# Decoder layer on eight cores: two head groups prepared in the prologue with their term rows spread by matmuls, the other groups and the second half prepared inside attention jobs 0 to 5

### What does this kernel compute?

```python
# 16 heads of 16 channels; scores are computed in f32 quality
x = x + self_attention(_layernorm(x), Wq, Wk, Wv, Wo)     # causal, ALiBi bias, softmax
x = x + cross_attention(_layernorm(x), ctx, ctx)          # no mask, no projections
x = x + _L0_ffn_ref(_layernorm(x), w_gate, w_up, w_down)  # silu(gate) * up, integer weights

def _L0_attn_ref(x, Wq, Wk, Wv, Wo):
    q, k, v = (proj(Wq), proj(Wk), proj(Wv))
    scores = jnp.einsum('bhqd,bhkd->bhqk', q, k) * scale
    bias = -slopes[:, None, None] * jnp.where(causal, dist, 0.0)
    scores = jnp.where(causal[None, None], scores + bias[None], -jnp.inf)
    attn = jax.nn.softmax(scores, axis=-1)
    out = jnp.einsum('bhqk,bhkd->bhqd', attn, v)
    return out.transpose(0, 2, 1, 3).reshape(B, T, D) @ Wo.T
```

### What was edited?

Only job groups 0 and 1 of the first half (heads 0 to 7) are now prepared in the prologue, from a small projection that holds the queries and keys of one group side by side. Their term rows are no longer written by DMA: matmuls with a 0/1 tile (`pick_rows`) spread the parts to 96 rows in PSUM, and ScalarE and VectorE copy these to lq and lk. The maxima of jobs 0 and 1 are added to the scores by a further matmul (`pick_head` with mT) instead of by rows sent by DMA. Heads 8 to 15 of the first half ("far", 0) are projected in the prologue too, and their rows still go by DMA. The projections q, k and v of the second half, the maxima of job 1 and the preparation of the cross keys move into the steps of jobs 0 to 5. Of the 32 constant rows per tile five are loaded (three of the ramp, two for the maxima) instead of all, and the matmuls read only the rows they need. The number of maxima hosted by each step is set anew.

```diff
-    WARM_UP = (22, 10, 8)
+    WARM_UP = 30
     MAX_AHEAD = 3
+    EARLY = 2
+    BY_PRODUCT = 2
 
     Q_TERMS, K_TERMS = (0, 0, 0, 1, 1, 2), (0, 1, 2, 0, 1, 0)
...
-    MAX_ROW = {S: SPARE, X: SPARE + 2}
+
+    RAMP_ROWS, MAX_ROWS = slice(SPARE, SPARE + 3), slice(SPARE + 3, SPARE + 5)
+    ALL_ROWS = MAX_ROWS.stop
+    UNSHIFTED_ROWS = {S: RAMP_ROWS.stop, X: SPARE}
 
 
...
 
-    FILLS = [(j, i) for j in range(2, NJ) for i in range(len(max_fills(j)))]
-    BESIDE_STEP = ["42", "44", "33", "23", "2211", "2202", "1042", "3232", "3231", "2031", "1123", "2313", "2320", "4130", "1100", "0000"]
+    FILLS = [(j, i) for j in range(1, NJ) for i in range(len(max_fills(j)))]
+    BESIDE_STEP = ["30", "33", "00", "44", "3322"] + ["2222"] * 9 + ["2220", "0000"]
     MT_LAG = 1
     HOSTED, MT_STEP = {}, {}
...
-    BEFORE = [("xt", 0), ("q", 0), ("k", 0), ("xt", 1), ("v", 0), ("q", 1), ("k", 1)]
-    FIRST = [("mt", 0), ("kx", 0), ("v", 1), ("kx", 1), ("mt", 1)]
+    FIRST = [("v", 0), ("xt", 1), ("mt", 0)]
 
     SIDE_AT = {
+        "k": [(0, 0)],
+        "q": [(0, 1)],
+        "v": [(1, 1)],
+        "kx": [(4, 0), (4, 2)],
         "ot": [(1, 1), (3, 0), (3, 1), (4, 0), (5, 1), (6, 1), (7, 1), (8, 0), (9, 2), (10, 0), (11, 2), (12, 1), (13, 1), (14, 1), (15, 1)],
-        "vx": [(3, 0)],
-        "wc": [(4, 0), (4, 2), (5, 2), (6, 1), (7, 0), (8, 0)],
-        "wf": [(4, 1), (5, 1), (5, 3), (6, 2), (7, 1), (8, 1)],
+        "vx": [(5, 1), (5, 3), (6, 0), (6, 2)],
...
-    LOAD_STEP = {(3, 1): 1, (6, 3): 2}
+    LOAD_STEP = {(2, 1): 1, (3, 1): 2}
...
+        w_first = w_stage[2][:, 0:2 * KC * D].rearrange("p (t k n) -> p t k n", t=2, k=KC)
+
+        def early_columns(t, g):
+            src = (Wq, Wk)[t][:, :, :].rearrange("p k (c s) -> p k c s", s=NH // 2)[:, :, :, 2 * g:2 * g + 2]
+            return w_first[:, t, :, 64 * g:64 * g + 64].rearrange("p k (c s) -> p k c s", s=2), src
+
+        def later_columns(t, k):
+            src = (Wq, Wk)[t][:, k, :].rearrange("p (m d s) -> p d s m", m=KC, d=HD)[:, :, 2 * EARLY:, :]
+            return w_first[:, t, k, 64 * EARLY:].rearrange("p (d s m) -> p d s m", d=HD, m=KC), src
...
+        SPLITS = [("far", 0), ("g", 0), ("k", 1), ("q", 1), ("far", 1), ("far", 2), ("q2", 0), ("q2", 1)]
...
+        ROWS_BY_ACT = [(0, 0), (0, 2), (1, 0), (1, 1)]
...
-                sp.dma_start(LQ[SPARE:128, :, cols], lq_rows[:, :, cols]).then_inc(s_lq_rows[b], 16)
-                sp.dma_start(LK[S][SPARE:128, :, cols], lk_self_rows[:, :, cols]).then_inc(s_lk_rows[S][b], 16)
+            def load_rows(to, row, src, at, signal):
+                sp.dma_start(to[row, :, :], src[at, :, :]).then_inc(signal, 16)
...
-            load_x(0)
-            load_x(1)
+                sp.dma_start(LQ[MAX_ROWS, GH * g:GH * g + GH, half_cols(b)],
+                             mT[j % MAX_AHEAD][0:2 * GH, :]).then_inc(s_mrow[j % MAX_AHEAD], 16)
+
+            sp.dma_start(rows[:, 0, :], x[0:128, :]).then_inc(s_x[0], 16)
             load_w(Wq, wq, s_w[0])
             load_w(Wk, wk, s_w[1])
-            load_rows(0)
+            sp.dma_start(rows[:, HT:NT, :], x[half_cols(1), :].rearrange("(c p) d -> p c d", p=128)).then_inc(s_x[2], 16)
+            load_rows(LQ, RAMP_ROWS, lq_rows, slice(4, 7), s_self_rows)
+            load_rows(LK[S], RAMP_ROWS, lk_self_rows, slice(4, 7), s_self_rows)
             load_w(Wv, wv, s_w[2])
-            load_rows(1)
-            for item, part in (("q", 0), 0), (("k", 0), 0), (("k", 0), 1):
-                send_part(sp, item, part)
+            load_rows(LK[S], MAX_ROWS, lk_self_rows, slice(0, 2), s_self_rows)
+            for part in (0, 1):
+                for of_keys in (False, True):
+                    send_part(sp, ("far", 0), part, of_keys)
             sp.dma_start(ctx_in[:, :, :], ctx.rearrange("(c p) d -> p c d", p=128)).then_inc(s_ctx, 16)
             load_ffn(0)
-            for item, part in (("q", 1), 0), (("q", 1), 1), (("q", 1), 2), (("k", 1), 0):
-                send_part(sp, item, part)
-            send_maxima(0)
-            for part in (1, 2):
-                send_part(sp, ("k", 1), part)
-            send_maxima(1)
-            load_w(Wo, wo, s_wo_in)
-            sp.dma_start(LK[X][SPARE:128, :, :], lk_cross_rows).then_inc(s_lk_rows[X], 16)
...
+                    if item[0] in ("q", "k", "q2"):
                         send_parts(sp, item)
-                if step == (2, 0):
-                    for m in range(KC):
-                        send_parts(sp, ("kx", m))
+                    if item[0] == "kx":
+                        send_parts(sp, ("far", item[1] + 1))
+                if step == (3, 0):
+                    load_w(Wo, wo, s_wo_in)
+                    load_rows(LK[X], RAMP_ROWS, lk_cross_rows, slice(4, 7), s_cross_rows)
+                    load_rows(LK[X], MAX_ROWS, lk_cross_rows, slice(2, 4), s_cross_rows)
                 if step in LOAD_STEP:
                     load_ffn(LOAD_STEP[step])
...
+            def group_projection(g):
+                at = 2 + g
+                side_banks[at].take((s_g_rest, g + 1))
+                for k in range(KC):
+                    for t in range(2):
+                        last = nc.tensor.matmul(side_ps[at][64 * t:64 * t + 64, 0:HALF], w_first[:, t, k, 64 * g:64 * g + 64], xT[:, k, half_cols(0)],
+                                                start=k == 0, stop=k == KC - 1)
+                last.then_inc(s_g_ps, 1)
+            def far_projection(t):
+                for k in range(KC):
+                    last = nc.tensor.matmul(pv_ps[:, HALF * t:HALF * t + HALF], w_first[:, t, k, 64 * EARLY:], xT[:, k, half_cols(0)],
+                                            start=k == 0, stop=k == KC - 1)
+                if t:
+                    last.then_inc(s_far_ps, 1)
+            def spread(g):
+                banks = [(side_banks[0], side_ps[0]), (side_banks[1], side_ps[1]), (score_banks[0], score_ps[0]), (score_banks[1], score_ps[1])]
+                for n, (bank, _) in enumerate(banks):
+                    bank.take((s_rows_dve, 2 * g + n // 2 + 1) if rows_by_dve(g, n) else (s_rows_act, ROWS_BY_ACT.index((g, n)) + 1))
+                for part in range(3):
+                    if part == 0:
+                        pe.wait_ge(s_pick[1], 6)
+                        pe.wait_ge(s_pick[2], 8)
+                    pe.wait_ge((s_g_hi, s_g_mid, s_g_lo)[part], g + 1)
+                    for n, (_, ps) in enumerate(banks):
+                        t, pair = n % 2, n // 2
+                        own = slice(64 * t, 64 * t + 64)
+                        for c in range(2):
+                            last = nc.tensor.matmul(ps[0:SPARE, HALF * c:HALF * c + HALF],
+                                                    pick_rows[own, part, 2 * pair + c, :, :].rearrange("p d i -> p (d i)"),
+                                                    group_parts(g)[own, part, :], start=part == c == 0, stop=part == 2 and c == 1)
+                        if part == 2:
+                            last.then_inc(s_rows_ps, 1)
...
+                by_product = j < BY_PRODUCT
+                rows_used = UNSHIFTED_ROWS[u] if by_product else ALL_ROWS
+                heads, more = score_fills(j, kt)[i], by_product or diagonal(j, kt)
+                of = [slice(wd * c, wd * c + wd) for c in range(len(heads))]
+                for c, h in enumerate(heads):
+                    last = nc.tensor.matmul(score_ps[n % RING][:, of[c]], LK[u][0:rows_used, GH * g + h, 128 * kt:128 * kt + 128],
+                                            LQ[0:rows_used, GH * g + h, q0:q0 + wd], start=c == 0 or not more, stop=not more)
+                if diagonal(j, kt):
+                    for c, h in enumerate(heads):
+                        last = nc.tensor.matmul(score_ps[n % RING][:, wd * c:wd * c + 128], ident_b[:, :], later[:, :],
+                                                start=False, stop=not by_product and h == heads[-1])
+                if by_product:
+
+                    pe.wait_ge(s_mt, j + 1)
+                    for c, h in enumerate(heads):
+                        last = nc.tensor.matmul(score_ps[n % RING][:, of[c]], pick_head[:, h, :],
+                                                mT[j % MAX_AHEAD][:, q0 - HALF * b:q0 - HALF * b + wd], start=False, stop=h == heads[-1])
                 last.then_inc(s_score, 1)
...
-            keep_warm(WARM_UP[0])
-            for item in BEFORE:
-                side_work(item)
-            keep_warm(WARM_UP[1])
+            keep_warm(WARM_UP)
+            pe.wait_ge(s_ln[0], HT)
+            for m in range(KC):
+                side_banks[m].take(((s_xt, s_xt_dve)[m], 1))
+                transposes(side_ps[m], ln, half_tiles(0), m).then_inc(s_xt_ps, 1)
+            pe.wait_ge(s_w_first[0], 6)
+            pe.wait_ge(s_xt, 1)
+            pe.wait_ge(s_xt_dve, 1)
+            for g in range(EARLY):
+                group_projection(g)
```

(181 more changed lines are left out.)

231 lines of the change are left out of this document (135 added, 96 removed), and 2 rows, old and new, of the table SIDE_AT.

### What does the profiler show before the change?

The page is one execution under the profiler, slowest core; times in us unless marked ns, Lnnn a source line. Parts: engine busy times, 40 slices in busy tenths (PEclk is TensorE's granted clock), DMA queues, the critical chain, the costliest instruction groups (busy, mean ns, idle before and its releaser), DMA issues.

```text
span 179.8 us, 3420 instructions; the slowest of 8 cores (162.9 to 179.8 us)
## 1 busy us (share of the span) xinstructions
PE 160.8 (89%) x1203; PEld 96.2 (54%) x1217; DVE 113.7 (63%) x315; ACT 102.3 (57%) x209; POOL 45.7 (25%) x91
## 2 busy tenths in 40 slices
PE   6778849899989999999999989999999999869991
PEld 6567738645535654444454543343345475259981
DVE  1473448399875587597976695778985533164551
ACT  2131203665498389866675867976945767621450
POOL 1438101533000432544006011010210214330260
PEclk9998875888888888888888888888888888886799
DMA  5799999470376105250000060000000000000002
GB/s 155 164 189 206 214 304 195 98 176 6 83 203 180 68 1 131 53 171 1 4 1 0 12 168 3 2 5 0 3 0 5 0 1 0 4 0 29 29 4 66
DMA packets 17027, 13.17 MB, mean 73 GB/s; under 512 B 1104, under 2 KB 16336, under 8 KB 16976
## 3 DMA queue, kind: packets, MB, share of 16 engines
q1 hardware_dynamic: 16816, 12.39, 29.4%
q0 software_dynamic: 192, 0.52, 1.4%
HBM read 6.03 MB, written 0.52 MB: 36 GB/s over the span
## 4 chain that ended last, share of the span: by engine, by line
PE 66%; ACT 8%; DVE 7%; DMA 6%; issue 5%; SPq 2%; POOL 2%; POOLq 0%; DVEq 0%; ACTq 0%
PE pv_ps L703 16%; PE score_ps L687 14%; PE max_ps L678 14%; DMA lk_self<-parts_k 5%; PE side L595 4%; ACT probs L873 3%; PE side L518 3%; PE side L561 2%; PE score_ps L691 2%; DVE mx L926 2%; PE side L579 2%; PE side L570 2%; DMA rows<-x_dram 2%; POOL hid_lo L444 2%; SPq L309 1%
## 5 line engine op out<-in xcount | busy, mean ns | idle before, releaser
L873 ACT ACTIVATE probs<-score_ps 128x512 f32<-128x512 f32 x104 | 56.7, 593 | 22.5 <-PE score_ps L687 12.7
L926 DVE TENSOR_REDUCE mx<-max_ps 128x1 f32<-128x512 f32 x64 | 41.9, 686 | 10.2 <-PE max_ps L678 9.0
L934 DVE CUSTOM_DVE_ANT_0 max_scratch<-max_ps,max_mask 128x128 bf16<-128x128 f32 (+3 forms) x64 | 28.4, 488 | 13.1 <-PE max_ps L678 12.6
L703 PE MATMUL pv_ps<-probs,v_cross 128*32 128x256 f32 x256 | 23.5, 445 | 0.5 <-ACT probs L873 0.3
L687 PE MATMUL score_ps<-lq,lk_cross 128*128 128x256 bf16 x128 | 22.8, 306 | 0.6 <-ACT probs L873 0.4
L678 PE MATMUL max_ps<-lk_cross,lq 128*128 128x512 bf16 x55 | 22.1, 437 | 0.5 <-DVE mx L926 0.4
L687 PE MATMUL score_ps<-lq,lk_self 128*128 128x256 bf16 (+1 forms) x96 | 18.1, 283 | 0.8 <-ACT probs L873 0.7
L417 POOL CAST mxp<-mx 128x8 bf16<-128x8 f32 x16 | 3.0, 189 | 62.1 <-DVE mx L934 36.4
L678 PE MATMUL max_ps<-lk_self,lq 128*128 128x128 bf16 (+3 forms) x59 | 14.6, 333 | 3.9 <-DMA lk_self<-parts_k 2.3
L687 PEld LDWEIGHTS score_ps<-lq,lk_cross 128*128 128x128 bf16 x128 | 12.5, 106 | 7.4 <-issue 3.1
L703 PE MATMUL pv_ps<-probs,v_self 128*32 128x256 f32 (+1 forms) x192 | 15.5, 401 | 0.0
(11 more groups left out here) (135 smaller groups left out, 260.4 us busy)
## 6 DMA issues: line engine op xcount, KB each, us to landing
lq<-parts_q SPq DMA_DIRECT2D x21, 128.0 KB, 2.5
lk_cross<-w_stage SPq DMA_DIRECT2D x12, 128.0 KB, 2.4
lk_self<-parts_k SPq DMA_DIRECT2D x11, 128.0 KB, 6.3
w_stage<-w_gate_dram SPq DMA_DIRECT2D x1, 768.0 KB, 10.9
w_stage<-w_up_dram SPq DMA_DIRECT2D x1, 768.0 KB, 5.1
w_stage<-w_down_dram SPq DMA_DIRECT2D x1, 768.0 KB, 5.3
rows<-x_dram SPq DMA_DIRECT2D x2, 256.0 KB, 3.3
lq<-lq_rows_dram SPq DMA_DIRECT2D x2, 256.0 KB, 9.3
```

The source lines that it names most:

```text
L703: last = nc.tensor.matmul(pv_ps[at:at + 32, HALF - wd:HALF], V[u][:, kt, NH // 2 * m + 2 * g + par, :], P[STEP_NO[j, kt] % P_RING][:, KC * ...
L873: nc.scalar.activation(P[n % P_RING][:, heads[0]:heads[-1] + 1, 0:wd], score_ps[e % RING][:, 0:len(heads) * wd].rearrange("p (h c) -> p h ...
L926: nc.vector.tensor_reduce(mx[j % MAX_AHEAD][:, r - HT * b, heads[0]:heads[0] + 1], ps[:, 0:keys], AX.X, ALU.max).then_inc(s_max, 1)
L934: last = nc.vector.tensor_tensor_reduce(max_scratch[n % 2][:, of], ps[:, of], max_mask[:, T - keys:T], 1.0, -3e38, ALU.add, ALU.max, mx[j ...
```

### How long did it take before?

| | |
|---|---|
| median of 3 runs | 183.3 us (182.48 to 183.59) |
| the profiled execution's own time | 183.62 us |
| its span (slowest core, core 2) | 179.8 us |
| spans of the eight cores | 162.9 to 179.8 us |
| mean granted clock, cores 2 and 3 | 0.822 and 0.826 |
| mean granted clock, the other six | 0.960 to 0.979 |
| TensorE busy | 160.8 us (89% of the span) |
| VectorE, ScalarE, GpSimd busy | 113.7, 102.3, 45.7 us |

### What was expected?

TensorE was taken to bound the kernel from the first score on: about 12 us of earlier start, less 11.1 us of work moved behind it, plus about 1 us from evenness, won some 2 us: 181.3 us, range 177.0 to 185.8 us.

### What happened to the run time?

Change in run time: +20.7%.

The changed kernel takes 220.95 us (219.9 to 229.59, ten runs) against 183.49 us before (182.48 to 184.67, ten runs); the ratio is 1.2067, with a 95% interval of 1.2013 to 1.212. In the profile of before, and by the times in all ten of its runs, at least two cores stay at a granted clock of some 0.81 for most of the span, the profile of the changed kernel has no such core, and a later set of 13 runs of the kernel before, ten of them without such a core, has a median of 172.35 us. Against that the change costs 48.6 us, and not the 37.5 us between the two medians above.

The account below looks back on a forecast made before the run.

Parts of the forecast that it names:

- is spread more evenly and the stretch waits less on VectorE and DMA: Hosted work beside the steps after the first score: more even spreading may gain about 1 us more.
- The start: Prologue up to job 0: first score near 21.5 us instead of 33.34 us, saving about 12 us.
- the two spreadings: Prologue: matmuls spreading the term rows of two groups, 24 of 256 columns per group, 3.1 us each.
- the copies: Prologue: copies after the first group's spreading matmuls, about 1.2 us.
- the balance: Whole kernel: earlier start against TensorE work moved behind it; with about 1 us from evenness, some 2 us won.
- the head start of about 12 us: Prologue: the time saved by the first score starting near 21.5 us instead of 33.34 us.
- 11.1 us of work moved behind it: TensorE after the first score: second-half q, k and v, context transposes, job 1 maxima, adding maxima; all comes back.
- q and k: Second-half projections of queries and keys, moved behind the first score: 4.2 us of TensorE work.
- v: Second-half projection v, moved behind the first score: 2.3 us of TensorE work.
- the transposes of the context: Context transposes moved behind the first score: twice 1.1 us of TensorE work.
- The way to the other side: Jobs 0 to 3: TensorE held 4 us, first score at 23 us, giving 187 us; slower by over 1%: 0.23.
- strongest rival: Jobs 0 to 3: far rows or VectorE hold TensorE, giving 187 us; slower by over 1%: 0.23.

### Why was the prediction wrong?

**The main cause.** The change was forecast at 181.3 us and took 220.95, because its new table of hosted row maxima (`BESIDE_STEP`, nearly everywhere two fills in a step; a fill is one product for the maxima with its reduction) leaves no work between a job's maxima and the job. The maxima are transposed in the last step ahead of the job, and TensorE then waits for ScalarE's copy and for a 4 KB DMA: 29.9 us in 14 waits, 6.3 of them at job 2 and 1.9 on average at each of jobs 4 to 15. The change with a lead (whole steps between the transposes and the job) of one to four steps put back for jobs 4 to 15 took 178.34 us; with one step of lead for jobs 5 to 15, 192.18 us. The kernel before with this table alone took 223.69 us, 40.0 us more than the 183.65 us of the same kernel without it, the slowest core at a clock of 0.81 at most for most of the span in both. And 42.6 us for the lead, 5.2 us for large loads in the way of the first maxima (below) and the 0.8 us that is left make up the 48.6 us between 220.95 us and the 172.35 us of the kernel before where no core is held at 0.81.

**The step that failed** is the sentence of the prediction that the hosted work (maxima made beside the steps of earlier jobs) "is spread more evenly and the stretch waits less on VectorE and DMA", by which about 1 us was to be won. It read the table as a load to be levelled. The table also sets a deadline: the last fill of job j fixes when its maxima start on their way (transpose, copy, issue, landing). Adding up the digits of the new table against three fills a job, then eight, would have put the last fill of job 8 in step 2 of job 7 and the transposes in step 3, with job 8 next; by hand, before any run. In the kernel before these transposes stood two steps ahead, one to four for every job from 2 on. What a DMA to lq takes was on the page of before all the same: 2.5 us to landing for the term rows, the median of 21.

**The second term, not in the sum at all, is the clock.** The prediction took every matmul at the cost of before. In the stretch from 90 to 140 us the mean granted clock is 0.77; around one border it runs so (us from the start; busy PE, PEld, DVE, ACT, POOL; then the clock):

```profile
100.40:104.20 3.80, 3.80 (x41) 2.00 (x39) 3.20 (x7) 1.68 (x3) 0.77 (x3) 1.00 0.00 0
104.30:106.40 2.10, 0.00 (x0) 0.00 (x0) 0.54 (x1) 0.36 (x1) 1.28 (x1) 1.00 0.01 2
106.40:112.50 6.10, 6.03 (x34) 2.94 (x35) 3.11 (x6) 3.89 (x7) 0.00 (x0) 0.57 0.00 0
112.60:116.50 3.90, 3.90 (x23) 2.38 (x22) 1.44 (x3) 1.58 (x3) 0.66 (x3) 0.81 0.00 0
116.60:118.30 1.70, 1.70 (x17) 0.69 (x15) 1.53 (x5) 1.09 (x2) 1.41 (x1) 1.00 0.00 0
```

Full clock, 2.1 us without a matmul, then 0.57, mostly the lower of the two levels (1.2 GHz) instead of 2.4 GHz, although TensorE is busy all the time; full clock again only shortly before the next border. The same group of four score matmuls shows the two levels in the chain of waits:

```profile
112.78 0.85 PE score_ps L781 x4
...
116.69 0.44 PE score_ps L781 x4
```

The clock does not fall behind every gap. Nine gaps of the changed kernel, ahead of jobs 5 to 13, last 2.16 to 2.26 us: behind eight of them the mean clock of the next 4 us is 0.50 to 0.65, and behind the one ahead of job 11 (2.24 us, up to 145.81 us) it is 1.00, as it is behind the shorter gaps ahead of jobs 14 and 15 (1.16 and 0.46 us). What sets the one apart was not found.

Taken together, the waits are paid nearly twice. Between the change and the change with its lead back, the spans differ by 42.3 us: 23.3 are waits, and 18.6 are the same 1279 matmuls, busy 168.3 instead of 149.7 us. Dummy matmuls in the gaps brought the time from 220.95 to 213.04 us and the mean clock of the slowest core from 0.854 to 0.895, with the maxima no earlier; the kernel's own matmuls were then busy 160.2 us. So 8.1 of the 18.6 us are shown by a run that changes only what fills the gaps; for the rest it is shown that they go when the waits go. The Trainium skill, page "TensorE: Matmul & The Clock Gate", section "HAM oscillation — how this bites in real kernels", tells of a kernel whose every tile starts at the low clock again because of a wait for DMA ahead of it, of some 3 to 5 us. The trace shows the same behind eight of nine waits, with 0.57 behind the one above and 1.00 ahead of it, but with waits of only 2.2 us, and behind the ninth it does not.

**The start: the right time, in part by luck.** The first score was put near 21.5 us and starts at 22.07 us, 11.3 us earlier than the 33.34 us before. Spreading the term rows by matmuls and copies does replace the 8.25 us of DMA. But two terms of that sum were wrong and made up for each other: the two spreadings were put at 3.1 us each and took 1.5 us each, 3.2 us less together, and the copies, put at 1.2 us, kept TensorE idle for 2.5 us behind the second far projection, until VectorE had copied the first key rows.

**What was right: the balance.** The sum held that the head start of about 12 us comes back as 11.1 us of work moved behind it, so that little is won. With the lead restored and the large loads moved into the prologue, so that hardly a wait for maxima was left, the kernel took 173.11 us against 172.35 us for the kernel before in the same runs, a ratio of 1.0067 (1.002 to 1.0115). Behind the first score TensorE is busy 129.4 to 133.4 us there (cores 1, 2 and 4), against 121.0 to 122.4 us before (cores 0, 4 and 6, which reach full clock), on core 4 of each 11.2 us more. Of the moved terms, q and k took 3.9 us (put at 4.2), v 1.9 (2.3) and the transposes of the context 1.7 (2.2). With both repairs the new prologue is worth nothing: 2 us of gain were forecast for the change, and 0.8 us of loss measured.

**The way to the other side was told in the wrong place.** The prediction's strongest rival was waits in jobs 0 to 3, for the far rows or for VectorE, at 187 us. There is a wait there, 6.33 us at job 2, but it is again for maxima. In the trace of the change the maxima are ready at 35.57 us, but their DMA is issued only at 38.76 us, behind twelve DMAs of the second half's term rows, which took about 1.0 us each to issue, and those behind 1.25 MB of context and gate weights; it landed 4.67 us later. With the lead back, moving only these two loads behind the maxima of jobs 2 and 3 cut this wait from 5.0 to 0.27 us and brought one of 4.80 us to job 4 (179.68 us in all); moving them into the prologue removed both. So the early loss is small DMAs in a backlog of large ones. It accounts for some 5 us (178.34 to 173.11, taken in two sets of runs), the lead for some 43.

### What carries over to other kernels?

When a schedule of work done ahead is rewritten, write down for each consumer where its last producer stands, and compare the steps between them with the latency of the way (here copy, issue and landing, some 2.2 us, against steps of under 2 us at full clock); an even load with no lead is worse than an uneven one with two steps. The Trainium skill, page "DMA: Bandwidth & Descriptors", section "Rules for kernel authors", says to issue a DMA early and wait for it late with compute between; the trace agrees, since with one step between, for most jobs, 14 waits of 29.9 us in all became 8 of 8.5 us. And a wait that comes back every job on the engine that bounds the kernel should be priced with the clock behind it, here 18.6 us on top of 23.3.

### What did the runs show of the hardware?

- A gap of only 2.2 us on TensorE, after 3.8 us of unbroken work at full clock, was followed by a mean granted clock of 0.57 for the next 6.1 us of nearly unbroken work. Of nine gaps of 2.16 to 2.26 us, eight were followed by 0.50 to 0.65 over 4 us and one by 1.00. The mean over this kernel was 0.854, and 0.952 with the lead put back (core 3).
- The 24 matmuls of 64 rows and 256 columns that spread one group took 1.51 us at full clock, 0.063 us each, where a score matmul of 128 rows and 256 columns took 0.13 us at a clock of 0.81. The clock alone makes less than half of this; what makes the rest was not tested.
- Issuing DMAs took longer behind large loads on the same queue: six term-row DMAs took 6.29 us to issue behind the context and gate loads, and 3.92 us where these had been loaded before.
- A 4 KB DMA landed 1.72 us after its issue when the DMA engines were idle, and 4.67 us after it with a backlog.
